# Two layer normalisations split: the mean taken off a matrix or a row, the scale applied behind the products, and the filter's input turned unnormalised

## The chip, the cores and the metric

The kernel runs on all eight cores of one Trainium2 chip, with no exchange between them. Each core works on one of two sequences (B = 2, 256 tokens of 256 features) and returns 64 of its tokens. The metric is the device time of the slowest core, in microseconds. TensorE multiplies matrices, VectorE (DVE in the rows) and ScalarE (ACT) do elementwise work, GpSimd (POOL) does some of it as well, and SyncE (SP) issues most transfers.

## The reference, cut to what matters

```python
def _layernorm(x, axis=-1, eps=1e-05):
    m = jnp.mean(x, axis=axis, keepdims=True)
    v = jnp.var(x, axis=axis, keepdims=True)
    return (x - m) / jnp.sqrt(v + eps)

x = x + _L0_xattn_ref(_layernorm(x, axis=-1), ctx_512, ...)     # stage 1: attention over 4096 rows, 16 heads
x = x + _L0_attn_ref(_layernorm(x, axis=-1), ...)               # stage 2: convolution, scan over 256 tokens, gate
x = x + _L0_ffn_ref(_layernorm(x, axis=-1), ...)                # stage 3: the filter
x = x + _L1_xattn_ref(_layernorm(x, axis=-1), ctx_512, ...)     # stage 4: attention over 4096 rows, one head
x = x + _L1_attn_ref(_layernorm(x, axis=-1), ...)               # stage 5: attention of 5 chosen queries a head
x = x + _L1_ffn_ref(_layernorm(x, axis=-1), ...)                # stage 6: 8 experts, the 2 best of each token

def _L0_ffn_ref(x, w_freq_real, w_freq_imag, bias):
    w = jax.lax.complex(w_freq_real, w_freq_imag)
    x_freq = jnp.fft.fft(x, axis=-1)
    y_freq = jnp.einsum('bnd,do->bno', x_freq, w)
    return jnp.real(jnp.fft.ifft(y_freq, axis=-1)) + bias

def _L1_ffn_ref(x, W1, W2, Wr):
    logits = jnp.einsum('btd,ed->bte', x, Wr)
    probs = jax.nn.softmax(logits / TEMPERATURE, axis=-1)
    ...
    h = jax.nn.silu(jnp.einsum('btd,efd->btef', x, W1))
    y = jnp.einsum('btef,edf->bted', h, W2)
```

The filter is linear, so the kernel makes it one 256 x 256 matrix and multiplies the normalised rows by it.

## The kernel before, in words

The kernel is one block with a program for each engine. The order on each engine is the order of the code; semaphores, waited for by hand, tie them. Tokens lie on partitions as two tiles of 128 (QT = 2), features as two halves of 128 (KF = 2). PSUM is one tensor `ps` of eight banks.

The six stages follow one another, since each needs the rows X that the one before left. Most of the span is stage 1 (scores, maxima, exponentials and values of eight pairs of heads), to about 218 us. Stage 2 is the scan: for each of 16 states TensorE broadcasts a row of B and of C, VectorE multiplies and scans, ScalarE copies the row of C to `c_bc` (line 727, a ring of two), GpSimd multiplies the states by it (line 586) and TensorE adds the products up. Its end is a product by `w_out`, a layer norm with weights (variance(2), lines 1462 and 1464), and the new X.

Stage 3, the filter, around line 1070. TensorE makes the matrix from `inverse_dft` and `uf` in bank 0, and ScalarE copies it to `m_dft` (line 734). `inverse_dft` comes by a transfer of 512 KB (line 450) that is issued when stage 1 ends. TensorE then runs ten warming products (`keep_busy(10, 3)`: products of the identity into a bank that nobody reads) and turns the normalised rows: `transpose_xn(3)` at line 814 waits for `ln_xn`. ScalarE copies the turned rows to `xnT` (`xnT_copy(3)`, line 611), TensorE multiplies them by `m_dft` into banks 1 and 2 ("y3"), and VectorE adds them to X (`add_product`, line 1348). Behind y3 TensorE has the products of weights with weights for stage 4, two more warming products and the turning of stage 4's rows.

VectorE's part of a layer norm is `variance(k, src)`: bn_stats (line 1335) and bn_aggr (line 1336) for each tile, then epsilon added (line 1338). GpSimd raises the variance to the power -1/2 (`rstd_of`, line 474), and VectorE writes xn = (X - mean) * rstd (`layernorm`, line 1344). `add_rows` (line 1469) adds a bias row to X, here the filter's.

Stage 6, the experts, has one layer norm of one tile of 128 rows, the core's 64 tokens twice: lines 1575 to 1580 on VectorE, line 602 on GpSimd. In between X's rows are copied from PSUM to `x6` (line 1578). TensorE runs `keep_busy(8, 3)` before it waits for xn6, turns it (line 1259), ScalarE copies it to `xT6` (line 784), and TensorE makes the hidden products of the first pair of experts, the router's logits, and the hidden products of the second pair. VectorE copies the logits to `r6` (line 1583), ScalarE takes their exponential, loads its table for Silu (line 787) and makes h = Silu(hidden) for each pair (line 792). TensorE turns h (line 1281) and multiplies by w2.

In stage 5 eight small products of TensorE each had a semaphore of their own or shared one of six names (`mT5_mm`, `numbers_mm`, `qsel_mm`, `ss5_ready`, `pT5_mm`, `o5_mm`, `oT5_mm`).

In matmul rows a float32 product shows as two instructions, so ten warming products are 20 rows of x20. L798 is the line of the helper `mm`.

Of the kernel before, what the change touches and what calls it, by code (L numbers as in the profile page):

```python
# [10 lines left out]
ALU = mybir.AluOpType  # L11
# [5 lines left out]
P = 128  # L17
# [54 lines left out]
def perceiver(nc, a):  # L72
    ctx = ExitStack()
    with ctx:
# [110 lines left out]
        hc = place("hc", 4, L)  # L185

# [418 lines left out]
        def _(act):  # L605
# [168 lines left out]
            act.wait_ge(s("ss5_ready"), 1)  # L774
# [5 lines left out]
            act.wait_ge(s("oT5_mm"), 1)  # L780
# [7 lines left out]
            for pr in range(EP):  # L788
                act.wait_ge(s("h_mm"), pr + 1)
                if pr >= 2:  # L790
                    act.wait_ge(s("hT_mm"), 2 * (pr - 1))
                act.activation(h6[:, pr % 2, :], ps[:, 2 * (pr % 2):2 * (pr % 2) + 2, :].rearrange("p a b -> p (a b)"),
                               ACT.Silu).then_inc(s("h_ready6"), 1)

        @block.tensor
        def _(pe):
# [13 lines left out]
            def transpose_xn(k, bank=6, between=None, whole=True):  # L810
                for h in range(QT):
                    pe.wait_ge(s("ln_xn"), QT * (TURNS[k] - 1) + h + 1)
                    for c in range(KF):
                        ins = pe.transpose(ps[:, bank + h, c * P:(c + 1) * P], xn[:, h, c * P:(c + 1) * P], ident)  # L814
# [255 lines left out]
            pe.wait_ge(s("inverse_in"), 16)  # L1070
# [4 lines left out]
            keep_busy(10, 3)  # L1075
            transpose_xn(3, whole=False)
# [133 lines left out]
            ins.then_inc(s("mT5_mm"), 1)  # L1210
# [5 lines left out]
            mm(ps[:, 7, 0:HU], ones[0:H, :], by_head[:, 0, :]).then_inc(s("numbers_mm"), 1)  # L1216
# [3 lines left out]
            ins.then_inc(s("numbers_mm"), 1)  # L1220
# [7 lines left out]
            ins.then_inc(s("qsel_mm"), 1)  # L1228
# [4 lines left out]
            ins.then_inc(s("ss5_ready"), 1)  # L1233
# [4 lines left out]
            ins.then_inc(s("pT5_mm"), 1)  # L1238
# [7 lines left out]
            ins.then_inc(s("o5_mm"), 1)  # L1246
# [5 lines left out]
            ins.then_inc(s("oT5_mm"), 1)  # L1252
# [61 lines left out]
        def _(dve):  # L1314
# [19 lines left out]
            def variance(k, src):  # L1334
                both(lambda h: dve.bn_stats(stats[:, h, :], src[:, h, :]))  # L1335
# [120 lines left out]
            for h in range(QT):  # L1456
# [7 lines left out]
            both(lambda h: dve.scalar_tensor_tensor(X[:, h, :], xn[:, h, :], rstd[:, h:h + 1], X[:, h, :],  # L1464
                                                    ALU.mult, ALU.add), ("ln_rstd", (3, 3)))
# [5 lines left out]
            layernorm(3, X)  # L1471
            add_rows(FB, 3)

# [216 lines left out]
```

## Time and profile before

| | us |
|---|---|
| median of 3 runs | 406.68 |
| lowest and highest of them | 402.63 and 408.18 |
| the profiled execution | 398.18 |
| its span on the slowest core (core 5) | 396.4 |
| spans of the eight cores | 392.5 to 396.4 |

Busy shares on core 5: TensorE 95%, VectorE 72%, ScalarE 53%, GpSimd 29%. The profiled execution is one execution, and it is shorter than each of the three runs; times of single instructions and waits come from it. A timeline row gives start, duration, engine, line, operation, what it writes and reads, how many instructions are merged in the row, and in brackets how long the engine had been idle before and what ended that.

### The profile page before, as it was taken

The numbers are of one execution on the slowest core, as the hardware profiler recorded it, in microseconds if no ns is written. First come the engines' busy times: TensorE is split into PE (matmuls) and PEld (weight loads), VectorE is DVE, ScalarE is ACT, GpSimd is POOL, SyncE is SP. The second block draws the span as 40 slices with busy tenths as digits, with TensorE's granted clock in tenths as the row PEclk, the third lists the DMA queues.
The fourth block names the chain that finished last, engine by engine and source line by source line (L and its number), as shares of the span: only waits on it lengthen the run. The fifth ranks groups of instructions, "written<-read, shape, count | busy, mean of one in ns | idle before, by whom it ended". The sixth has DMA issues, their size and how long they took to land.

```text
span 396.4 us, 7606 instructions; the slowest of 8 cores (392.5 to 396.4 us)
## 1 busy us (share of the span) xinstructions
PE 375.2 (95%) x2938; PEld 234.6 (59%) x2938; DVE 284.6 (72%) x399; ACT 211.2 (53%) x414; POOL 114.0 (29%) x156
## 2 busy tenths in 40 slices
PE   7798799999999999999999989989998999999996
PEld 5465555444555555555544764448888989873553
DVE  6568689866999999999802579976688866823331
ACT  2343568877999998989898441111205418112210
POOL 7769840267395000000000017751000007100000
PEclk9989969999999999999999999999999999999999
DMA  7758813377734799871000799004900000291000
GB/s 180 202 155 189 256 43 81 67 152 260 186 82 108 187 255 237 207 210 41 0 2 2 231 340 324 8 1 116 307 3 2 0 2 0 84 291 52 1 2 7
DMA packets 15748, 48.28 MB, mean 122 GB/s; under 512 B 3536, under 2 KB 7648, under 8 KB 14560
## 3 DMA queue, kind: packets, MB, share of 16 engines
q1 hardware_dynamic: 12128, 41.69, 37.9%
q10 hardware_dynamic: 2208, 3.64, 3.4%
q0 software_dynamic: 1376, 2.48, 2.8%
q8 instruction: 23, 0.38, 0.5%
q14 instruction: 13, 0.11, 0.1%
HBM read 37.33 MB, written 7.14 MB: 112 GB/s over the span
## 4 chain that ended last, share of the span: by engine, by line
PE 71%; DVE 11%; issue 9%; ACT 3%; DMA 2%; POOL 1%; SPq 1%; ACTq 0%; POOLq 0%; DVEq 0%
PE ps L798 69%; DVE mxp L1360 3%; DVE h_st L1445 3%; DVE ps L1439 2%; ACT probs L687 2%; DMA w_q<-in_wq_rows 2%; PE ps L1281 1%; DMA q_stack<-q_lo 1%; POOL rstd L474 1%; DVE stats L1335 1%; ACT v_all L643 0%; PE ps L814 0%; SPq L423 0%; ACT xnT L611 0%; POOL qm_lo L598 0%
## 5 line engine op out<-in xcount | busy, mean ns | idle before, releaser
L1360 DVE TENSOR_REDUCE mxp<-ps 128x2 f32<-128x1024 f32 x128 | 154.3, 1224 | 19.4 <-PE ps L798 18.4
L687 ACT ACTIVATE probs<-ps 128x512 f32<-128x512 f32 x256 | 136.4, 602 | 15.6 <-PE ps L798 6.4
L798 PEld LDWEIGHTS ps<-q_stack,k_stack 49*128 49x128 f32 x512 | 61.2, 188 | 56.8 <-ACT probs L687 47.2
L798 PE MATMUL ps<-q_stack,k_stack 49*128 49x256 f32 x512 | 92.7, 312 | 1.9 <-ACT probs L687 1.1
L798 PE MATMUL ps<-k_stack,q_stack 49*128 49x512 f32 x256 | 90.1, 459 | 4.2 <-DVE mxp L1360 2.2
L798 PE MATMUL ps<-probs,v_all 128*17 128x256 f32 x1024 | 81.3, 390 | 0.3 <-ACT probs L687 0.2
L798 PEld LDWEIGHTS ps<-k_stack,q_stack 49*128 49x128 f32 x256 | 44.0, 187 | 10.7 <-issue 5.5
L474 POOL TENSOR_TENSOR rstd<-mv,minus_half 128x2 f32<-128x2 f32 x6 | 4.4, 726 | 158.4 <-DVE mv L1338 158.4
L798 PEld LDWEIGHTS ps<-probs,v_all 128*17 128x17 f32 x1024 | 17.1, 95 | 18.3 <-issue 0.7
L586 POOL TENSOR_TENSOR hc<-h_st,c_bc 128x256 f32<-128x256 f32 x31 | 21.9, 723 | 17.1 <-DVE h_st L1445 10.7
L798 PE MATMUL ps<-hc,ident 128*128 128x256 f32 x64 | 21.3, 426 | 2.0 <-POOL hc L586 1.2
L745 ACT ACTIVATE p<-p 128x512 f32<-128x512 f32 x16 | 10.0, 632 | 22.9 <-DVE p L1504 22.9
L1445 DVE TENSOR_TENSOR_SCAN h_st<-a_dec,ps 128x256 f32<-128x256 f32 x32 | 20.2, 674 | 0.5
L1372 DVE RECIPROCAL xn<-ps 128x128 f32<-128x128 f32 x4 | 3.8, 953 | 20.8 <-PE ps L798 20.8
L798 PE MATMUL ps<-ct_raw,w_kv 128*128 128x512 f32 x32 | 17.6, 653 | 0.7 <-DMA ct_raw<-in_ctxT 0.7
L727 ACT ACTIVATE c_bc<-ps 128x256 f32<-128x256 f32 x16 | 6.0, 384 | 21.9 <-POOL hc L586 19.4
L643 ACT ACTIVATE v_all<-ps 128x512 f32<-128x512 f32 x16 | 9.6, 598 | 14.3 <-PE ps L798 14.1
L798 PE MATMUL ps<-p,ctxN 128*128 128x256 f32 x64 | 16.0, 380 | 1.2 <-ACT p L745 1.2
L798 PE MATMUL ps<-w_kv,ct_raw 128*128 128x256 f32 x64 | 16.9, 408 | 0.0
L798 PEld LDWEIGHTS ps<-hc,ident 128*128 128x128 f32 x64 | 9.8, 188 | 10.5 <-POOL hc L586 9.8
L563 POOL TENSOR_TENSOR k_hi<-k_raw,one_col 128x512 fp32r<-128x512 f32 x8 | 8.3, 1040 | 26.5 <-ACT k_raw L623 26.5
L798 PE MATMUL ps<-ident 128*128 128x128 f32 x96 | 14.0, 306 | 1.6 <-POOLq L485 1.6
(270 smaller groups left out, 575.5 us busy)
## 6 DMA issues: line engine op xcount, KB each, us to landing
w<-in_w SPq DMA_DIRECT2D x8, 2048.0 KB, 16.4
k_stack<-k_parts SPq DMA_DIRECT2D x48, 128.0 KB, 3.3
k_stack<-k_parts SPq DMA_DIRECT2D x48, 64.0 KB, 3.6
k_parts<-k_hi SPq DMA_DIRECT2D x4, 512.0 KB, 3.9
k_parts<-k_lo SPq DMA_DIRECT2D x4, 512.0 KB, 5.3
w_all<-in_packed SPq DMA_DIRECT2D x2, 1006.0 KB, 8.3
ct_raw<-in_ctxT SPq DMA_DIRECT2D x3, 512.0 KB, 9.0
k_stack<-k_hi POOLq DMA_DIRECT2D x24, 64.0 KB, 4.7
```

Source lines behind the costliest of these rows:

```text
L474: pool.tensor_tensor(rstd, mv[:, :, 1:2].rearrange("p h a -> p (h a)"), minus_half, ALU.pow).then_inc(s("ln_rstd"), 1)
L563: step(pool.tensor_tensor(k_hi[:, c, part], k_raw[:, i % 4, :], one_col.to_broadcast([P, PK]), ALU.mult))
L586: pool.tensor_tensor(hc[:, k % 4, :], h_st[:, k % 4, :], c_bc[:, n % 2, :], ALU.mult).then_inc(s("hc_ready"), 1)
L643: act.activation(v_all[:, 2 * v:2 * v + 2, :, 0:DH], ps[:, value_bank(v), :].rearrange("p (k h d) -> p k h d", k=2, d=DH), ACT.Copy).then_ ...
L687: act.activation(probs[:, g % PRING, :], ps[:, score_bank(p, st, j), :], ACT.Exp, scale=SCALE).then_inc(s("p_ready"), 1)
L727: act.activation(c_bc[:, n % 2, :], ps[:, 2 + n % 2, 0:L], ACT.Copy).then_inc(s("c_bc_ready"), 1)
L745: act.activation(p4[:, k % 4, :], p4[:, k % 4, :], ACT.Exp).then_inc(s("p4_ready"), 1)
L798: return pe.matmul(out, lhsT, rhs, start=start, stop=stop, skip_group_check=True)
L1281: ins = pe.transpose(ps[:, turned_bank(pr) + b, k * P:(k + 1) * P], h6[:, pr % 2, ft * P:(ft + 1) * P], ident)
L1360: dve.tensor_reduce(mxp[:, p % 2, :, qt, c:c + 1], ps[:, bank:bank + 2, :], AX.X, ALU.max).then_inc(s("mx_used"), 1)
L1439: dve.tensor_tensor(b_in, u, ps[:, n % 2, 0:L].unsqueeze(1).to_broadcast([P, KF, L]), ALU.mult).then_inc(s("b_used"), 1)
L1445: dve.tensor_tensor_scan(h_st[:, k % 4, :], a_dec[:, c, n:n + 1].to_broadcast([P, L]), b_in[:, c, :], 0.0, ALU.mult, ALU.add).then_inc(s(" ...
```

## The change

Three edits and one that makes room for them.

The filter. For a row x with mean m and scale r, (x - m) r M = r x (C M), where C takes the mean off each column of M. M is the product of `inverse_dft` turned and `uf`, so C M comes if each row of `inverse_dft` loses its own mean. ScalarE does that in place (`centre`): one activation with factor -1/256 and a sum that is read out as the negative mean, one that adds it. Four such pairs, one for each 128 x 256 piece, stand in the scan loop before the copies of `c_bc` for states 8 to 11. TensorE waits for them (`centred`) before it makes the matrix. It turns X itself, as soon as line 1464 has written it (that now counts `ln_xn`), without the ten warming products. VectorE makes the statistics of X, adds the bias row, and then X = y3 * rstd + X in one operation, in place of xn and of the sum.

The experts. xn6 = X - mean comes straight from PSUM behind bn_aggr. The scale is applied as the factor of the four Silus and to the router's logits.

Stage 5's small products count one semaphore, `mm5_done`, which each waiter asks for a place in their order.

```diff
@@ scalar, the scan loop
+            def centre(r, c):
+                done = 2 * (KF * r + c)
+                if done:
+                    act.wait_ge(s("centred"), done)
+                act.activation(negative, inverse_dft[:, r, c, :], ACT.Identity, scale=-1.0 / D,
+                               accum_out=negative_mean[:, r, c:c + 1]).then_inc(s("centred"), 1)
+                act.wait_ge(s("centred"), done + 1)
+                act.activation(inverse_dft[:, r, c, :], inverse_dft[:, r, c, :], ACT.Identity,
+                               bias=negative_mean[:, r, c:c + 1]).then_inc(s("centred"), 1)
+
             for n in range(NST):
+                if n == NST // 2:
+                    act.wait_ge(s("inverse_in"), 16)
+                if n >= NST // 2 and n < NST // 2 + 2 * KF:
+                    centre((n - NST // 2) // KF, n % KF)
                 act.wait_ge(s("c_ready"), n + 1)
...
@@ scalar, the experts
+                if pr == 0:
+                    act.wait_ge(s("ln_rstd"), LNS)
                 act.activation(h6[:, pr % 2, :], ps[:, 2 * (pr % 2):2 * (pr % 2) + 2, :].rearrange("p a b -> p (a b)"),
-                               ACT.Silu).then_inc(s("h_ready6"), 1)
+                               ACT.Silu, scale=rstd6).then_inc(s("h_ready6"), 1)
...
@@ tensor, the filter
-            pe.wait_ge(s("inverse_in"), 16)
+            pe.wait_ge(s("centred"), 4 * KF)
             for m in range(KF):
                 ins = passes(ps[:, 0, m * D:(m + 1) * D], [(inverse_dft[:, r, c, m * P:(m + 1) * P], uf[:, r, c, :])
                                                            for r in range(2) for c in range(KF)])
             ins.then_inc(s("late_weights"), 1)
-            keep_busy(10, 3)
-            transpose_xn(3, whole=False)
+            transpose_xn(3, whole=False, src=X)
...
@@ tensor, stage 5 (one of eight)
-            ins.then_inc(s("mT5_mm"), 1)
+            ins.then_inc(s("mm5_done"), 1)
...
@@ vector, the filter
-            both(lambda h: dve.scalar_tensor_tensor(X[:, h, :], xn[:, h, :], rstd[:, h:h + 1], X[:, h, :],
-                                                    ALU.mult, ALU.add), ("ln_rstd", (3, 3)))
+            dve.wait_ge(s("ln_rstd"), 3)
+            for h in range(QT):
+                dve.wait_ge(s("tile_step"), tiles[0] - QT + h + 1)
+                dve.scalar_tensor_tensor(X[:, h, :], xn[:, h, :], rstd[:, h:h + 1], X[:, h, :], ALU.mult, ALU.add
+                                         ).then_inc(s("ln_xn"), 1)
...
-            layernorm(3, X)
-            add_rows(FB, 3)
-
-            add_product(1, "y3_ready", (1, 2))
+            variance(3, X, ("ln_xn", [QT * (TURNS[3] - 1) + h + 1 for h in range(QT)]))
+            dve.wait_ge(s("ln_tr"), QT * TURNS[3])
+            step(dve.tensor_tensor(X, X, all_tiles(rows[:, FB, :]), ALU.add))
+            dve.wait_ge(s("ln_rstd"), 4)
+            both(lambda h: dve.scalar_tensor_tensor(X[:, h, :], ps[:, 1 + h, 0:D], rstd[:, h:h + 1], X[:, h, :],
+                                                    ALU.mult, ALU.add), ("y3_ready", (1, 2)))
...
@@ vector, the experts
             step(dve.bn_aggr(mv6, st6))
+
+            dve.tensor_scalar(xn6, ps[:, 4, 0:D], mv6[:, 0:1], None, ALU.subtract).then_inc(s("xn6_ready"), 1)
             dve.tensor_scalar(mv6[:, 1:2], mv6[:, 1:2], EPS, None, ALU.add).then_inc(s("ln_var"), 1)
             step(dve.tensor_copy(x6, ps[:, 4, 0:D]))
+
+            dve.wait_ge(s("r_mm"), 1)
             dve.wait_ge(s("ln_rstd"), LNS)
-            dve.tensor_scalar(xn6, x6, mv6[:, 0:1], rstd6, ALU.subtract, ALU.mult).then_inc(s("xn6_ready"), 1)
-
-            dve.wait_ge(s("r_mm"), 1)
-            dve.tensor_copy(r6, ps[:, 7, 0:E]).then_inc(s("r_copied"), 1)
+            dve.tensor_scalar(r6, ps[:, 7, 0:E], rstd6, None, ALU.mult).then_inc(s("r_copied"), 1)
```

TensorE's order in the filter before, around the matrix product (from `inverse_dft`) and y3 (from `m_dft`):

```order
L798 MATMUL ps<-w_all,conv 128x256 x4
L798 MATMUL ps<-uf,inverse_dft 128x256 x8
L798 MATMUL ps<-ident 128x128 x10
L814 MATMUL ps<-ident,xn 128x128 x4
L798 MATMUL ps<-m_dft,xnT 128x256 x4
L798 MATMUL ps<-w_all 128x128 x2
L798 MATMUL ps<-vecs,w_all 128x1 x2
```

The same place now (L824 is the line of the helper `mm`, L840 that of the turning):

```order
L824 MATMUL ps<-w_all,conv 128x256 x4
L824 MATMUL ps<-uf,inverse_dft 128x256 x8
L840 MATMUL ps<-ident,X 128x128 x4
L824 MATMUL ps<-m_dft,xnT 128x256 x4
L824 MATMUL ps<-w_all 128x128 x2
L824 MATMUL ps<-vecs,w_all 128x1 x2
```

The ten products of the identity are gone, and what is turned directly behind the matrix product is X, not xn.

ScalarE's order before, in the scan loop and behind it (L727 copies the row of C, L734 the matrix, L611 the turned rows):

```order
L712 ACTIVATE xnT<-ps,vecs 128x256
L727 ACTIVATE c_bc<-ps 128x256 x2
L730 ACTIVATE uf<-ps 128x1024
L727 ACTIVATE c_bc<-ps 128x256 x14
L734 ACTIVATE m_dft<-ps 128x512
L611 ACTIVATE xnT<-ps 128x2x128 x2
L737 ACTIVATE w_qk<-ps 128x258
```

Now, from the last six copies of the loop's first half on (L751 is the copy of the row of C now, L737 and L740 are the two lines of `centre`):

```order
L751 ACTIVATE c_bc<-ps 128x256 x6
L737 ACTIVATE negative,negative_mean<-inverse_dft 128x256
L740 ACTIVATE inverse_dft<-inverse_dft,negative_mean 128x256
L751 ACTIVATE c_bc<-ps 128x256
L737 ACTIVATE negative,negative_mean<-inverse_dft 128x256
L740 ACTIVATE inverse_dft<-inverse_dft,negative_mean 128x256
```

A pair of activations on the inverse table now stands ahead of each of the next four copies of c_bc (two of the four pairs are shown); the copies of m_dft and xnT behind the loop keep their order.

VectorE's order in the filter before, from the last step of stage 2 to the next statistics:

```order
L1464 SCALAR_TENSOR_TENSOR X<-xn,rstd,X 128x256 x2
L1335 BN_STATS stats<-X 128x6 x2
L1336 BN_AGGR mv<-stats 128x2 x2
L1338 TENSOR_SCALAR mv<-mv 128x2
L1344 TENSOR_SCALAR xn<-X,mv,rstd 128x256 x2
L1469 TENSOR_TENSOR X<-X,rows 128x512
L1348 TENSOR_TENSOR X<-X,ps 128x256 x2
L1335 BN_STATS stats<-X 128x6 x2
```

The same place now:

```order
L1492 SCALAR_TENSOR_TENSOR X<-xn,rstd,X 128x256 x2
L1360 BN_STATS stats<-X 128x6 x2
L1361 BN_AGGR mv<-stats 128x2 x2
L1363 TENSOR_SCALAR mv<-mv 128x2
L1501 TENSOR_TENSOR X<-X,rows 128x512
L1503 SCALAR_TENSOR_TENSOR X<-ps,rstd,X 128x256 x2
L1360 BN_STATS stats<-X 128x6 x2
```

The scaling that wrote xn is gone, the bias row follows the statistics directly, and the last step reads rstd and PSUM.

## Rows read from the trace of the kernel before

**Rows 1.** Spans and clocks of the cores, the slowest one.
```profile
core 5: 396.4 us, clock 0.985
```

**Rows 2.** Chain of waits, filter stage: start us, us, what.
```profile
273.08 0.70 POOL rstd L474
...
273.81 0.42 DVE xn L1344
...
274.28 0.45 PE ps L814 x2
...
274.75 0.39 ACT xnT L611
...
275.28 5.09 PE ps L798 x36
```

**Rows 3.** Timeline, filter stage: start us, us, engine, line, operation, [idle before <-releaser].
```profile
268.23 3.62 PE L798 MATMUL ps<-uf,inverse_dft 128*128 128x256 f32 x16
...
271.05 0.88 DVE L1464 SCALAR_TENSOR_TENSOR X<-xn,rstd,X 128x256 f32<-128x256 f32 x2 [0.26 <-POOL rstd L474]
...
271.68 2.39 PE L798 MATMUL ps<-ident 128*128 128x128 f32 x20
...
271.88 0.60 ACT L734 ACTIVATE m_dft<-ps 128x512 f32<-128x512 f32 x1 [9.88 <-PE ps L798]
...
272.84 0.17 DVE L1338 TENSOR_SCALAR mv<-mv 128x2 f32<-128x2 f32 x1
...
274.58 0.69 DVE L1469 TENSOR_TENSOR X<-X,rows 128x512 f32<-128x512 f32 x1
...
276.52 0.42 DVE L1348 TENSOR_TENSOR X<-X,ps 128x256 f32<-128x256 f32 x1 [1.25 <-PE ps L798]
```

**Rows 4.** Timeline, from the experts' normalisation to the first turning of h.
```profile
356.10 1.95 PE L798 MATMUL ps<-ident 128*128 128x128 f32 x16
...
356.76 0.18 DVE L1576 BATCH_NORM_AGGREGATE mv<-st 128x2 f32<-128x6 f32 x1
...
357.05 0.41 DVE L1578 COPY x<-ps 128x256 f32<-128x256 f32 x1
...
357.87 0.41 DVE L1580 TENSOR_SCALAR xn<-x,mv,rstd 128x256 f32<-128x256 f32 x1 [0.40 <-POOL rstd L602]
...
358.34 0.44 PE L1259 MATMUL ps<-ident,xn 128*128 128x128 f32 x2 [0.29 <-DVE xn L1580]
...
365.78 1.01 ACT L792 ACTIVATE h<-ps 128x1024 f32<-128x1024 f32 x1
...
366.96 0.85 PEld L1281 LDWEIGHTS ps<-ident,h 128*128 128x128 f32 x8 [0.81 <-ACT h L792]
```

**Rows 5.** Activations of line 753: duration ns min/median/max, starts.
```profile
L753 ACT ACTIVATE qm_hi<-q_hi,head_mask x16: 492/505/509, 329.3 to 336.3; 128x256 fp32r<-128x256 f32 x16
```

**Rows 6.** Timeline, the accumulator's read behind the softmax of stage 5.
```profile
350.58 0.19 ACT L776 ACTIVATION_READ_ACCUMULATOR p<-ps,c 80x1 f32 x1
```

**Rows 7.** Timeline of ScalarE, scan loop, one copy of c_bc.
```profile
257.84 0.38 ACT L727 ACTIVATE c_bc<-ps 128x256 f32<-128x256 f32 x1 [1.50 <-POOL hc L586]
```

**Rows 8.** The inverse table: its transfer's start (218.3) and time to landing.
```profile
L450 SPq DMA_DIRECT2D inverse_dft<-in_dft x1: 389/389/389, 218.3 to 218.3; - x1
...
DMA to landing us min/median/max: 4.9/4.9/4.9
```

**Rows 9.** ScalarE by line and form, 210 to 270 us: busy us, mean ns.
```profile
L727 ACT ACTIVATE c_bc<-ps 128x256 f32<-128x256 f32 x16 | 6.0, 384 | 21.9 <-POOL hc L586 19.4 <-PE ps L798 2.5
L702 ACT ACT_TABLE_LOAD x1 | 1.3, 1283 | 0.0
...
L712 ACT ACTIVATE xnT<-ps,vecs 128x256 f32<-128x256 f32 x2 | 0.9, 474 | 0.7 <-PE ps L798 0.6
```

**Rows 10.** Windows of core 5: us, busy (x), ..., PEclk, DMA share, GB/s.
```profile
44.00:50.00 6.00, 4.67 (x34) 3.45 (x38) 3.39 (x4) 4.43 (x10) 4.39 (x21) 1.00 0.71 238
50.00:57.00 7.00, 7.00 (x53) 3.72 (x52) 5.17 (x6) 3.88 (x8) 4.45 (x13) 0.52 0.23 61
```

More of the change, by code:

```diff
@@ L185, in perceiver @@
         hc = place("hc", 4, L)
+        negative, negative_mean = place("negative", D), place("negative_mean", 2, KF)
         yT, gate = conv, xnT
@@ L349, in wait_stack, with wait_mm5 @@
                 engine.wait_ge(s(f"ks_soft{c}"), 16 * (3 + 6 * p))
+        MM5 = {"maxima": 1, "row numbers": 2, "column numbers": 3, "queries": 4, "scores": 5, "turned": 6,
+               "outputs": 7, "heads": 8}
+        def wait_mm5(engine, product):
+            engine.wait_ge(s("mm5_done"), MM5[product])
         def units_of(un):
@@ L808, in keep_busy, with transpose_xn @@
                     mm(ps[:, bank, 0:P], ident, ident)
-            def transpose_xn(k, bank=6, between=None, whole=True):
+            def transpose_xn(k, bank=6, between=None, whole=True, src=xn):
                 for h in range(QT):
@@ L813, in transpose_xn @@
                     for c in range(KF):
-                        ins = pe.transpose(ps[:, bank + h, c * P:(c + 1) * P], xn[:, h, c * P:(c + 1) * P], ident)
+                        ins = pe.transpose(ps[:, bank + h, c * P:(c + 1) * P], src[:, h, c * P:(c + 1) * P], ident)
                     ins.then_inc(s("ln_tr"), 1)
@@ L1219, in _ @@
                 ins = mm(ps[0:HU, 0, i:i + 1], by_head[:, i, :], ones[0:H, 0:1])
-            ins.then_inc(s("numbers_mm"), 1)
+            ins.then_inc(s("mm5_done"), 1)
             project_rows(1, 1)
@@ L1227, in _ @@
                              qt == 0, qt == QT - 1)
-            ins.then_inc(s("qsel_mm"), 1)
+            ins.then_inc(s("mm5_done"), 1)
             add_bias(1, 0)
@@ L1251, in _ @@
                 ins = mm(ps[:, 0, c * P:(c + 1) * P], om5[:, c * P:(c + 1) * P], oneT)
-            ins.then_inc(s("oT5_mm"), 1)
+            ins.then_inc(s("mm5_done"), 1)
             keep_busy(3, 7)
@@ L1332, in both, with variance @@
                     tiles[0] += 1
-            def variance(k, src):
-                both(lambda h: dve.bn_stats(stats[:, h, :], src[:, h, :]))
+            def variance(k, src, ready=None):
+                both(lambda h: dve.bn_stats(stats[:, h, :], src[:, h, :]), ready)
                 both(lambda h: dve.bn_aggr(mv[:, h, :], stats[:, h, :]))
@@ L1543, in _ @@
                                   ).then_inc(s("mx5_used"), 1)
-            dve.wait_ge(s("mT5_mm"), 1)
+            wait_mm5(dve, "maxima")
             mT5 = ps[0:H, 6, 0:L]
@@ L1556, in _ @@
                                   ).then_inc(s("by_head_ready"), 1)
-            dve.wait_ge(s("numbers_mm"), 1)
+            wait_mm5(dve, "row numbers")
             dve.tensor_tensor(oneN, ps[:, 7, 0:HU].unsqueeze(1).to_broadcast([P, QT, HU]),
                               row_number.unsqueeze(2).to_broadcast([P, QT, HU]), ALU.is_equal).then_inc(s("oneN_ready"), 1)
-            dve.wait_ge(s("numbers_mm"), 2)
+            wait_mm5(dve, "column numbers")
             step(dve.tensor_copy(c5, ps[0:HU, 0, 0:2]))
@@ L1563, in _ @@
             dve.tensor_scalar(c5[:, 1:2], c5[:, 1:2], -SCALE, None, ALU.mult).then_inc(s("nm5_ready"), 1)
-            dve.wait_ge(s("qsel_mm"), 1)
+            wait_mm5(dve, "queries")
             dve.tensor_tensor(qsel, ps[:, 1, 0:KF * P].rearrange("p (c h) -> p c h", h=P)[:, :, 0:HU], bd5, ALU.mult
                               ).then_inc(s("qsel_ready"), 1)
-            dve.wait_ge(s("pT5_mm"), 1)
+            wait_mm5(dve, "turned")
             dve.tensor_copy(pT5, ps[:, 3, 0:QT * P].rearrange("p (c h) -> p c h", h=P)[:, :, 0:HU]
```

14 lines of the change are left out of this document (7 added, 7 removed).

## The prediction

> **What bounds the kernel now.** I read the spans of the cores first. Core 5 is the slowest, at 396.4 us [rows 1]; the profiled execution took 398.18 us, so 1.8 us lie outside the span. The median of the runs shown is 406.68 us. The sum below is made against the profiled execution, and its difference is carried over to the median. All eight cores run the same program, so an edit of a serial stage takes the same from each of them.
>
> Then I read the chain of waits where the change works. In the filter stage the chain goes VectorE statistics, GpSimd's power (0.70 us at 273.08), VectorE's scaling, TensorE's turning, ScalarE's copy, and then TensorE without a gap for 5.09 us from 275.28 on [rows 2]. So what starts TensorE's y3 products sets everything behind them. The timeline of that stage shows who waits: the matrix product ends at 271.85 (268.23 + 3.62), where ScalarE takes up its copy, and TensorE then fills its time with 20 warming rows until 274.07, since the normalised input xn isn't there [rows 3]. The same shape comes again ahead of the experts: VectorE's statistics, the power, xn6, and TensorE's turning at 358.34 [rows 4]. Both stages are serial; the long attention stages, in which TensorE is busy all the time, aren't touched.
>
> **Part 1, the filter.** The mean goes out of the inverse table, the scale goes to the product, and TensorE turns X itself. What the chain then is, from rows:
> - X's first half is written by 271.05 + 0.48 = 271.53 and the second by 271.93, as two overlapping operations take 0.88 us [rows 3]. TensorE's last matrix product leaves room for the next instruction at 271.68, where the first warming row stands [rows 3]. The warming products are gone, so the turning of X begins there instead of at 274.28 [rows 2].
> - ScalarE copies m_dft from 271.88 on for 0.60 us [rows 3], and only then the turned X. So its own order is what is late next: the first xnT copy can't start before 272.48. Before, the copy started at 274.75 and y3 at 275.28, that is 0.53 later [rows 2]. Now y3 starts at 272.48 + 0.53 = 273.01. That is 275.28 - 273.01 = 2.27 us earlier.
> - Is VectorE in time? Its statistics end unchanged at 272.84 + 0.17 = 273.01 [rows 3]. The bias rows follow at once and take 0.69 us [rows 3], to 273.70; the power takes 0.70 us from 273.08, to 273.78 [rows 2]. The first y3 reaches VectorE 276.52 - 275.28 = 1.24 us after its start [rows 2, 3], now at 274.25. So both are hidden, with 0.47 us to spare. The row that adds the bias costs nothing while that cover holds; it also waits for the second turning, which is done near 272.5.
> - The last step becomes multiply and add. Two such operations take 0.88 us, an add 0.42 [rows 3], so the second one passes on some 0.05 us later. Part of it may be hidden beside TensorE's own weight products; I charge the whole 0.05.
> Behind y3 TensorE's 5.09 us stay as they are [rows 2] and move as one. Part 1: -2.27 + 0.05 = -2.2 us. Bounds: -1.9 if ScalarE's copy doesn't follow at once and VectorE's extra counts twice, -2.4 if it overlaps m_dft's end.
>
> **Part 2, the centring on ScalarE.** Four visits of two activations each are put into the scan loop ahead of the c_bc copies of steps 8 to 11. A visit: two 128x256 activations at no more than 0.505 us, the row with a pointer operand [rows 5], one read of the accumulator at 0.19 [rows 6], and some 0.05 for its own wait: 1.25 us. ScalarE sits idle for 1.50 us ahead of each c_bc copy of 0.38 [rows 7], so a visit fits. Behind the visit stands that step's c_bc copy; GpSimd's product of the step waits for it, and TensorE's broadcast two steps on. As the copy starts when GpSimd ends the step two back, it has one period of 1.50 + 0.38 = 1.88 us in hand before anyone lacks it. Cost 0; with the 1.50 us used up and the cover gone it would be the overrun of four visits less 1.88. The table is there since 218.3 + 4.9 = 223.2 [rows 8], and TensorE asks for the centred one after 268. Only 8 rows more of ScalarE, 5 us, lie beside the loop.
>
> **Part 3, ahead of the experts.** Before: statistics, epsilon, copy, power, then xn6, and TensorE turns at 358.34 with 0.29 us of idle ahead of it, put down to xn6 [rows 4]. Now xn6 comes straight behind the mean: from 356.76 + 0.18 + 0.04 = 356.98 for 0.41 us, the price of the copy from the same bank [rows 4], so it is there at 357.39. That is 0.9 us earlier. But the 16 warming rows that begin at 356.10 and end at 358.05 are left in [rows 4]. A next instruction starts up to 0.17 us ahead of the end of the last (271.68 against 271.85 in rows 3), so between 357.88 and 358.05, not at 357.4; I take 357.95. So the wait for VectorE is replaced by the row of warming products: 358.34 - 357.95 = 0.39 us, not 0.9.
> Then the hidden products run as before. The scale moves into the Silu: four activations of 1.01 us [rows 4] get a pointer operand. A 128x256 activation with one takes 0.474 us, without 0.384 [rows 9], so 0.09 more. The Trainium skill has the rule that speaks against this edit (ScalarE: Activation LUTs, What ACT_TABLE_LOAD costs): each per-partition pointer operand adds about 93 ns. The trace bears it out with 90 ns, and by either the sum is the same. What that does is a matter of cover: the first Silu ends at 365.78 + 1.01 = 366.79 and TensorE takes it at 366.96 [rows 4], 0.17 us later. xn6 was taken 0.06 us after its end (357.87 + 0.41 against 358.34 in rows 4), so some 0.11 of it is free. The router's first operation, now a multiplication with a pointer in place of a copy, is ahead of that Silu on the same chain; I put 0.06 on it, as an estimate from its small size. 0.09 + 0.06 against 0.11 leaves 0.04, and I take 0.05 us. The other three Silus end long before their turning. Part 3: -0.39 + 0.05 = -0.34, bounds 0 (the Silu fully exposed and a slower PSUM read) and -0.4.
>
> **Part 4, one counter for eight products.** TensorE issues them in order and each waiter asks for its own place, so no waiter is freed later or earlier: 0, bounds -0.1 and +0.1 for eight steps that each take some hundredths.
>
> **The sum.** -2.2 + 0 - 0.34 + 0 = -2.5 us. Against the profiled execution 398.18 - 2.5 = 395.7 us; against the median 406.68 - 2.5 = 404.2 us, 0.6% less. By the bounds -1.8 to -2.9. About 2% is what a measurement of this kernel can tell from no change, so the forecast lies within it.
>
> **Rivals.**
> 1. TensorE's clock falls. The filter's warming products are gone, and TensorE now has gaps between the turning, at 272.5, and y3, at 273.0. For it: core 5 shows such a fall, 0.52 over 50 to 57 us, after a stretch in which TensorE was busy for 4.67 of 6 us [rows 10]. Against it: the gap is half a microsecond, the stage is shorter by more than the warming took away, and the warming behind it stays. The price is that of the fall seen: 7 x 0.48 = 3.4 us of full-speed time, in the next stage, where TensorE works without a gap. 404.2 + 3.4 = 407.6 us, slower than before by 0.9. It decides from a fall of 2.5 / 0.48 = 5 us on.
> The Trainium skill has the rule behind it (TensorE: Matmul & The Clock Gate, Part 1: The HAM clock gate): the idle array is gated to 1.2 GHz and activity releases it to 2.4. The trace has both levels, 1.00 and a fall to about half.
> 2. Centring holds the scan. If each change of function between Silu, Copy and Identity reloaded ScalarE's table at 1.28 us [rows 9], a visit would take 1.25 + 2 x 1.28 = 3.8 us, 2.3 over the idle time, four times 9.2, less the 1.88 in hand: +7.3 us, 411.5 us. Against it: that stretch has Silus, Copies and an Identity and only one load [rows 9].
> 3. The filter's gain is hidden. If something else than xn held y3 (the m_dft copy later than I read it, or the turned X waiting), only Part 3 would be left: 406.3 us. For it: the m_dft copy is the next in line. Against it: its end at 272.48 is 2.3 us ahead of the copy that counts now.
> 4. The warming ahead of the experts doesn't hold the turning back, as nothing needs its result, and the whole 0.9 us comes: 403.6 us. Against it: TensorE works in order.
>
> **How the numbers follow.** Forecast 0.82, rival 1 0.07, rival 2 0.02, rival 3 0.05, rival 4 0.04. The likeliest gives 404.2. The shown runs spread from 402.63 to 408.18, 4 us below and 1.5 above their median, and the profiled one lies 8.5 below; a median of as many new runs moves by a few microseconds for that alone. So the range goes from 399.0 to 408.0, which takes in rival 1 and the bounds. Faster by over 2% (under 398.5) 0.06, mostly from that spread; slower by over 2% (over 414.8) 0.02, from rivals 1 and 2 together with it; within 0.92.
>
> **What would show each step.** In the changed trace: ScalarE's first xnT copy of this stage follows m_dft's copy at once, y3 starts about 1.15 us behind the matrix product's end, and VectorE is idle for about 0.5 us ahead of the first multiply and add. In the loop the c_bc copies keep their period of 1.88 us and the last one stands where it stood. At the experts the turning stands directly behind the warming products, with xn6 done 0.5 us before. The granted clock stays at 1.00 from 265 us on. I am wrong if the stage from the matrix product to the first hidden product gives back less than 1.8 us or more than 2.9, or if the scan stage gets longer.

## The result, and the profile after

| | before | changed |
|---|---|---|
| median, us | 406.64 | 400.57 |
| lowest and highest | 400.64 and 411.54 | 395.56 and 408.69 |
| runs | 12 | 12 |

The ratio of the changed kernel to the one before is 0.989, with a 95% interval of 0.984 to 0.994; it compares only the executions in which no half of the chip ran slower at a lower clock, while the medians are over all twelve. By 0.989 that is 4.5 us faster; I had forecast 2.5 us, 0.6%, which is at the slow end of the interval. The median of 400.57 lies in the range of 399.0 to 408.0, 3.6 us below the 404.2 that I took as likeliest.

The time is that of the slowest of eight cores, and what makes a core the slowest is decided mostly in stage 1, which the change doesn't touch. The end of that stage (ScalarE's last copy of o_raw) on core 0 and then on core 1 of the changed kernel's profiled execution:

```profile
214.84 0.38 ACT L703 ACTIVATE o_raw<-ps 128x256 f32<-128x256 f32 x1 [0.75 <-PE ps L824]
```
```profile
224.34 0.38 ACT L703 ACTIVATE o_raw<-ps 128x256 f32<-128x256 f32 x1 [0.74 <-PE ps L824]
```

The two cores differ by 9.5 us there. Core 1 had run at half clock for 20 us of that stage, where core 0 had a granted clock of 1.00. Its windows (busy and count of each engine, then granted clock, DMA share, GB/s):

```profile
50.00:60.00 10.00, 10.00 (x68) 5.08 (x62) 6.86 (x6) 4.83 (x9) 4.04 (x12) 0.50 0.15 43
60.00:70.00 10.00, 10.00 (x68) 5.52 (x70) 6.13 (x7) 4.84 (x9) 0.00 (x0) 0.50 0.13 39
```

So an effect of a few microseconds is better read from stretches of each core than from the slowest core's total. I take ScalarE's copies as marks, since both kernels have them all. A stretch goes from the start of one copy to the start of the next one named, except that the scan is taken to the end of the last c_bc copy, and the filter from there. The numbers are the same on all eight cores within 0.02 us except where a spread is given.

| stretch | before | changed |
|---|---|---|
| first c_bc copy to the last (the scan) | 27.98 | 27.98; 29.2 to 29.3 on cores 1, 3 and 5 |
| last c_bc copy to w_qk's copy (end of stage 2, filter) | 17.85 | 15.47 |
| w_qk's copy to oT's (stages 4 and 5) | 74.4 to 74.9 | 74.5 to 74.9, 75.7 on cores 6 and 7 |
| of it, w_qk's copy to the next xnT copy | 0.77 | 0.80 to 0.81 |
| oT's copy to xT's (the experts' normalisation) | 4.12 | 3.60 |
| xT's copy to the end of y (the experts) | 35.11 | 35.19 |

The change's own part is -2.38 + 0.03 - 0.52 + 0.08 = -2.8 us on every core. The 0.03 us are inside stages 4 and 5, whose total takes one of two values some 0.4 us apart in both kernels, so they show only in the short stretch at its start.

Cores 6 and 7 of this execution have 0.8 to 0.9 us more in stage 4. Their granted clock is 0.81 from 309 to 313 us, with TensorE busy all that time, and it is 1.00 before and behind that. No core of the later kernels with this filter has more than 74.9 us there as long as the warming of that stage is left in, so it isn't put down to the change; what brings it about isn't shown.

The filter of the changed kernel, core 2, as a timeline:

```profile
266.62 3.62 PE L824 MATMUL ps<-uf,inverse_dft 128*128 128x256 f32 x16
...
269.38 0.88 DVE L1492 SCALAR_TENSOR_TENSOR X<-xn,rstd,X 128x256 f32<-128x256 f32 x2 [0.19 <-POOL rstd L482]
270.08 0.67 PE L840 MATMUL ps<-ident,X 128*128 128x128 f32 x4
...
270.28 0.60 ACT L758 ACTIVATE m_dft<-ps 128x512 f32<-128x512 f32 x1 [9.88 <-PE ps L824]
...
270.77 0.66 ACT L619 ACTIVATE xnT<-ps 128x256 f32<-128x256 f32 x2
...
271.25 0.68 DVE L1501 TENSOR_TENSOR X<-X,rows 128x512 f32<-128x512 f32 x1
271.30 1.97 PE L824 MATMUL ps<-m_dft,xnT 128*128 128x256 f32 x8 [0.55 <-ACT xnT L619]
271.42 1.06 POOL L482 TENSOR_TENSOR rstd<-mv,minus_half 128x2 f32<-128x2 f32 x1 [2.08 <-DVE mv L1363]
272.57 0.48 DVE L1503 SCALAR_TENSOR_TENSOR X<-ps,rstd,X 128x256 f32<-128x256 f32 x1 [0.64 <-POOL rstd L482]
```

Against [rows 3]: the warming row is gone and the turning of X stands in its place, 0.16 us before the product's modelled end. ScalarE goes from m_dft to xnT without a gap, 0.49 us after the start of the first; it used to be 2.87. y3 starts 1.02 us after m_dft's copy, where it started 3.40 after. GpSimd's power is now finished (272.48) at nearly the moment when the first y3 is (271.30 + 1.24 = 272.54), so the three engines arrive together. The profile puts VectorE's wait down to GpSimd.

What the chain is made of now, core 2, to be held against [rows 2]:

```profile
264.79 5.46 PE ps L824 x24
...
270.28 0.60 ACT m_dft L758
270.88 0.28 ACT xnT L619
271.16 0.14 issue
271.30 5.09 PE ps L824 x36
```

GpSimd, VectorE's scaling and the turning, each a link in [rows 2], have left it.

Ahead of the experts, same core, beside [rows 4]:

```profile
352.14 1.95 PE L824 MATMUL ps<-ident 128*128 128x128 f32 x16
...
353.02 0.48 DVE L1608 TENSOR_SCALAR xn<-ps,mv 128x256 f32<-128x256 f32 x1
...
353.92 0.38 PE L1284 MATMUL ps<-ident,xn 128*128 128x128 f32 x2
354.34 0.38 ACT L808 ACTIVATE xT<-ps 128x256 f32<-128x256 f32 x1 [3.22 <-PE ps L1284]
```

xn6 ends at 353.50, and the turning begins 0.42 us later, without idle time: what it stands behind is the warming.

The scan loop's ScalarE, one visit of the centring:

```profile
245.18 0.41 ACT L737 ACTIVATE negative<-inverse_dft 128x256 f32<-128x256 f32 x1
245.49 0.19 ACT L737 ACTIVATION_READ_ACCUMULATOR negative<-inverse_dft 128x1 f32 x1
245.71 0.51 ACT L740 ACTIVATE inverse_dft<-inverse_dft,negative_mean 128x256 f32<-128x256 f32 x1
246.79 0.39 ACT L751 ACTIVATE c_bc<-ps 128x256 f32<-128x256 f32 x1 [0.57 <-POOL hc L594]
```

The idle time ahead of the c_bc copy is 0.57 us in place of 1.50 [rows 7], so a visit uses 0.93 of it, and the copy comes when it came.

### The profile page after: what moved, and what is told of

Same layout as the page of the kernel before. It is cut to its first block, busy times and chain, and to the rows that moved or that the text cites. A ratio compares the mean times of both kernels' runs of the same rounds, so it can differ in the third digit from the quotient of the medians.

```text
span 400.9 us, 7579 instructions; the slowest of 8 cores (390.1 to 400.9 us)
## 1 busy us (share of the span) xinstructions
PE 380.4 (95%) x2918; PEld 237.6 (59%) x2918; DVE 284.7 (71%) x397; ACT 215.1 (54%) x426; POOL 114.4 (29%) x156
## 4 chain that ended last, share of the span: by engine, by line
PE 77%; DVE 6%; DMA 4%; POOL 4%; ACT 4%; issue 4%; SPq 1%; DVEq 0%; ACTq 0%; POOLq 0%
PE ps L824 76%; DVE h_st L1470 2%; DMA w_q<-in_wq_rows 2%; ACT probs L695 2%; DMA k_stack<-k_hi 2%; POOL k_stack L496 2%; DVE ps L1464 2%; PE ps L1306 1%; POOL k_stack L504 1%; DMA q_stack<-q_lo 1%; DVE mxp L1385 1%; POOL q_stack L530 0%; POOL hc L594 0%; DVE k_lo L1378 0%; PE ps L840 0%
## 5 line engine op out<-in xcount | busy, mean ns | idle before, releaser
L824 PEld LDWEIGHTS ps<-q_stack,k_stack 49*128 49x128 f32 x512 | 64.0, 196 | 59.5 <-ACT probs L695 49.9
L824 PE MATMUL ps<-k_stack,q_stack 49*128 49x512 f32 x256 | 94.0, 478 | 5.0 <-DVE mxp L1385 1.9
L824 PE MATMUL ps<-q_stack,k_stack 49*128 49x256 f32 x512 | 96.2, 321 | 1.9 <-ACT probs L695 1.1
L824 PE MATMUL ps<-probs,v_all 128*17 128x256 f32 x1024 | 84.5, 405 | 0.3 <-ACT probs L695 0.2
L824 PEld LDWEIGHTS ps<-k_stack,q_stack 49*128 49x128 f32 x256 | 46.1, 196 | 11.5 <-issue 5.5
L824 PEld LDWEIGHTS ps<-probs,v_all 128*17 128x17 f32 x1024 | 17.3, 96 | 19.0 <-issue 2.5
L824 PE MATMUL ps<-hc,ident 128*128 128x256 f32 x64 | 22.6, 464 | 1.7 <-POOL hc L594 1.2
L824 PE MATMUL ps<-ct_raw,w_kv 128*128 128x512 f32 x32 | 16.8, 627 | 0.5 <-DMA ct_raw<-in_ctxT 0.4
L824 PE MATMUL ps<-p,ctxN 128*128 128x256 f32 x64 | 16.0, 380 | 1.2 <-ACT p L769 1.2
L824 PEld LDWEIGHTS ps<-hc,ident 128*128 128x128 f32 x64 | 11.5, 213 | 8.9 <-POOL hc L594 6.8
L751 ACT ACTIVATE c_bc<-ps 128x256 f32<-128x256 f32 x16 | 6.0, 384 | 19.4 <-PE ps L824 11.1
L824 PE MATMUL ps<-w_kv,ct_raw 128*128 128x256 f32 x64 | 16.1, 391 | 0.0
L824 PE MATMUL ps<-w,xT 128*64 128x512 f32 x64 | 14.6, 599 | 0.5 <-ACT xT L808 0.5
```

The costliest lines, as they stand in the source:

```text
L751: act.activation(c_bc[:, n % 2, :], ps[:, 2 + n % 2, 0:L], ACT.Copy).then_inc(s("c_bc_ready"), 1)
L824: return pe.matmul(out, lhsT, rhs, start=start, stop=stop, skip_group_check=True)
```

## The experiments

The slowest core's time scatters by several microseconds from stage 1 alone, so each experiment is judged by the stretches. A second figure is shown beside them: of each execution the span of its least disturbed (shortest) core, and of these the median. It is 393.0 to 393.2 us for the kernel before (7, 13 and 23 executions on three chips) and 390.1 for the changed one (12).

**The filter's part alone.** From the changed kernel, the experts' lines as before:

```diff
-            dve.tensor_scalar(xn6, ps[:, 4, 0:D], mv6[:, 0:1], None, ALU.subtract).then_inc(s("xn6_ready"), 1)
+            dve.tensor_scalar(xn6, x6, mv6[:, 0:1], rstd6, ALU.subtract, ALU.mult).then_inc(s("xn6_ready"), 1)
...
-                               ACT.Silu, scale=rstd6).then_inc(s("h_ready6"), 1)
+                               ACT.Silu).then_inc(s("h_ready6"), 1)
```

> Only the filter's part of the change (and the one counter); the experts' normalisation is as before. Theory (the gain is two shortened serial chains, and they add): from m_dft's copy to w_qk's copy 5.6 us in place of 7.97, from oT's copy to xT's copy 4.1 as before, in all 2.4 us less. Rival (the measured 1.1% comes from something else, as a change in TensorE's clock by the warming taken away): the whole 4 to 5 us are here, and the stages outside the filter are shorter too.

Measured: the last c_bc copy to w_qk's 15.47 us, oT's copy to xT's 4.12, the experts 35.11, stages 4 and 5 74.8 to 74.9. The filter gives 2.38 us and nothing outside it is shorter. Median 404.87 (395.95 to 419.08, 4 runs), which tells nothing at this size.

**The experts' part alone**, on the kernel before:

```diff
-            dve.tensor_scalar(xn6, x6, mv6[:, 0:1], rstd6, ALU.subtract, ALU.mult).then_inc(s("xn6_ready"), 1)
+            dve.tensor_scalar(xn6, ps[:, 4, 0:D], mv6[:, 0:1], None, ALU.subtract).then_inc(s("xn6_ready"), 1)
...
-                               ACT.Silu).then_inc(s("h_ready6"), 1)
+                               ACT.Silu, scale=rstd6).then_inc(s("h_ready6"), 1)
```

> Only the experts' part of the change; filter and semaphores as before. Theory: from oT's copy to xT's copy 3.6 us in place of 4.12, and 0.1 given back behind it by the scale in Silu and the router, in all 0.4 us less. Rival (nothing of it is seen, since the warming covers it): 4.1 and 0.

Measured: 17.85 us for the filter as before, 3.61 from oT's copy to xT's and 35.19 for the experts. So 0.51 is gained and 0.08 given back, and the two parts add up to the whole. Over 4 runs the ratio was 0.989 (0.982 to 0.997) for a kernel that is 0.43 us shorter on every core by its stretches, 0.1%. The scatter of the slowest core is the likeliest reading, with an interval that doesn't hold it all: the same caution goes for the 0.989 of the whole change.

This kernel has no centring in its scan, and its scan took 29.3 us on cores 1 and 5. Core 1's windows:

```profile
240.00:242.00 2.00, 0.62 (x3) 0.57 (x4) 1.97 (x4) 1.32 (x3) 0.71 (x2) 1.00 1.01 352
242.00:244.00 2.00, 2.00 (x8) 1.35 (x7) 1.97 (x4) 0.38 (x1) 1.51 (x4) 0.74 0.95 254
244.00:246.00 2.00, 2.00 (x6) 1.12 (x5) 1.97 (x4) 0.38 (x1) 1.53 (x3) 0.50 1.03 442
```

TensorE is busy for 0.62 of 2 us at the scan's start, and then the clock falls to half. It is the same fall, worth 1.3 us, that cores 1, 3 and 5 of the changed kernel show. There too it comes at the scan's start and is over before the first centring, so the centring doesn't cause it.

**The filter's warming put back**, everything else as changed:

```diff
+            keep_busy(10, 3)
             transpose_xn(3, whole=False, src=X)
```

> The changed kernel with the ten warming products put back ahead of the turning of X. Theory (the filter's gain needs TensorE free to turn at once): the turning stands behind them, from m_dft's copy to w_qk's copy it is 7.6 to 7.8 us, only 0.2 to 0.4 less than in the kernel before. Rival (the gain comes from the scale applied behind the product, wherever the turning stands): 5.6 to 6.

Measured: last c_bc copy to w_qk's 17.43 us where the kernel before has 17.85 and the changed one 15.47. Of that, 7.55 lie behind the start of m_dft's copy. The ratio was 0.996 (0.991 to 1.001). On core 2:

```profile
272.55 2.39 PE L824 MATMUL ps<-ident 128*128 128x128 f32 x20
...
274.78 0.60 PE L840 MATMUL ps<-ident,X 128*128 128x128 f32 x4
275.20 0.66 ACT L619 ACTIVATE xnT<-ps 128x256 f32<-128x256 f32 x2 [1.85 <-PE ps L840]
```

The turning waits behind the warming. Of the filter's 2.38 us 1.96 are there only if TensorE is left free; the reordered normalisation with the warming in place gives 0.42.

**Four warming products ahead of the experts in place of eight:**

```diff
-            keep_busy(8, 3)
+            keep_busy(4, 3)
```

> The changed kernel with 4 warming products ahead of the experts' turning in place of 8. Theory (with xn6 straight behind the mean the warming is what the turning waits for): xn6 ends 0.06 us before the turning, which comes 0.36 us earlier; from oT's copy to xT's copy 3.2 to 3.3 us in place of 3.6. Rival (something else holds it, or the clock falls in the gap): 3.6, or a granted clock below 1.00 in the expert stage.

Measured: oT's copy to xT's 3.30 us, 0.30 less, the experts 35.19 as in the changed kernel. TensorE now waits 0.37 us, and for xn6 (core 2):

```profile
350.85 1.05 PE L824 MATMUL ps<-ident 128*128 128x128 f32 x8
...
351.73 0.48 DVE L1608 TENSOR_SCALAR xn<-ps,mv 128x256 f32<-128x256 f32 x1
...
352.27 0.44 PE L1284 MATMUL ps<-ident,xn 128*128 128x128 f32 x2 [0.37 <-DVE xn L1608]
```

The warming was what the turning waited for. The median of the 5 runs is 405.61 us, which tells nothing at this size; the shortest core's is 390.0.

**More work in the centring.** Two, and in a second kernel four, activations whose result isn't used stand ahead of each of the four:

```diff
+                for i in range(2):
+                    act.activation(negative, inverse_dft[:, r, c, :], ACT.Identity, scale=-1.0 / D
+                                   ).then_inc(s("extra"), 1)
+                    act.wait_ge(s("extra"), 2 * (done // 2) + i + 1)
```

> The changed kernel with two more activations, each waited for, ahead of each of the four centrings; their result isn't used. A visit of 0.94 us becomes about 1.9, 0.4 over the 1.50 us of idle time that a c_bc copy had ahead of it. Theory (each copy has one period of 1.88 us in hand): four overruns come to 1.5 us, below that, and from the first c_bc copy to the last it is 27.98 us as before. Rival (the overrun of every visit is paid): 29.5.

> The same with four more activations: a visit of about 2.8 us, 1.3 over the idle time, four times 5.1. Theory (one period of 1.88 us in hand): the scan is longer by 5.1 - 1.9 = 3.2 us, 31.2 from the first c_bc copy to the last. Rival (every overrun is paid): 33.1; rival (ScalarE is off the path altogether): 27.98.

Measured with two: 27.96 to 27.99 us on all cores. A visit's period becomes 2.10 us, 0.22 over 1.88, and ScalarE has no idle time left in four of them. The fourth visited copy comes 0.88 us late, and the next is back in its place, with 0.63 us of idle time ahead of it in place of 1.50. So the loss is taken up within one period and nothing is lost.

With four, core 1, from the first visited copy on:

```profile
249.36 0.36 ACT L755 ACTIVATE c_bc<-ps 128x256 f32<-128x256 f32 x1
...
252.36 0.36 ACT L755 ACTIVATE c_bc<-ps 128x256 f32<-128x256 f32 x1
...
258.38 0.64 ACT L755 ACTIVATE c_bc<-ps 128x256 f32<-128x256 f32 x2
260.32 0.38 ACT L755 ACTIVATE c_bc<-ps 128x256 f32<-128x256 f32 x1 [1.30 <-POOL hc L594]
```

A period is 3.00 us, 1.12 over 1.88, and the fourth visited copy is 4.5 us late. The copy at 260.32, the fourteenth, starts 26.45 us behind the first where it started 23.82 behind: 2.63 late, which is 4.5 less the one period of 1.88 in hand. It is so on all six cores without a clock fall at the scan's start. Both rivals fall, since they ask for 4.5 and 0 there.

The whole loss is another matter. The last copy ends 3.7 us late, where I had expected 3.2, and m_dft's copy comes 2.7 to 4.2 us late. The last c_bc copy now waits for TensorE, not for GpSimd, and what goes beyond 2.6 comes with a fall of TensorE's clock. Core 4:

```profile
253.00:256.00 3.00, 2.08 (x7) 0.96 (x8) 2.93 (x6) 2.84 (x8) 1.41 (x2) 1.00 0.00 0
256.00:259.00 3.00, 2.27 (x6) 1.27 (x7) 2.48 (x5) 1.65 (x6) 1.59 (x3) 0.72 0.01 3
259.00:262.00 3.00, 3.00 (x8) 1.90 (x8) 1.69 (x3) 0.68 (x2) 2.55 (x4) 0.50 0.00 0
262.00:265.00 3.00, 3.00 (x8) 1.94 (x7) 2.23 (x5) 0.38 (x1) 1.45 (x2) 0.50 0.00 0
```

TensorE gets less to do while ScalarE holds the copies up, and then its clock falls to half for some 10 us. All eight cores of this kernel have that fall at the scan's end, and no core with two extra activations has it. So a visit that overruns its cover can cost more than the overrun. The centring as it is stays far from that.

**Silu without the scale** (the hidden layer is then that of rows that aren't scaled):

```diff
-                               ACT.Silu, scale=rstd6).then_inc(s("h_ready6"), 1)
+                               ACT.Silu).then_inc(s("h_ready6"), 1)
```

> The changed kernel with the scale left out of the four Silus (the hidden layer is then that of rows that aren't scaled). Theory (the pointer operand adds 0.09 us to the first Silu, which is bare by then): from xT's copy to the start of the first turning of h 8.15 us in place of 8.24. Rival (the router's first operation alone gives the 0.1 back): 8.24 stays.

Measured on core 2: xT's copy at 359.39, first turning of h at 367.54, 8.15 us; the changed kernel has 354.34 and 362.57, 8.23. The experts take 35.11. So the 0.08 us given back go with the Silu's pointer, which takes it from 1.01 or 1.02 to 1.11 us. They come to light because the router's chain ahead of it is 0.11 us later as well and has used up the 0.11 of cover; by that sum either alone would have stayed hidden, and for the router alone this run shows it.

**No warming in stages 3 to 6.** The changed kernel without its `keep_busy` calls of 2, 10, 4, 3 and 8 products:

> The changed kernel without any warming products in stages 3 to 6 (2, 10, 4, 3 and 8 of them removed). Theory of the clock (the gaps that warming filled make it fall): a granted clock below 1.00 in stage 4, 5 or 6 on most cores, and the experts' stage, 30 us at full speed, longer by 3 us or more. Rival (the gaps are too short to matter, and the warming is only in the way): clock 1.00 from the filter to the end, oT to xT 3.0 to 3.3 us, and 0.4 to 1.0 us less in all than the changed kernel.

Measured: 415.22 us (6 runs) against 404.83 (7). Stages 4 and 5 take 76.5 to 79.4 us, 78.3 or more on six of the cores, from oT's copy to xT's it is 3.3 to 4.0, and the experts take 36.9 to 37.6. By these stretches the kernel is 4 to 6 us longer than the changed one on every core; the shortest core's median is 394.2. The rest of the slowest core's excess isn't explained by them. Core 3's windows:

```profile
321.00:324.00 3.00, 0.42 (x2) 0.39 (x3) 2.13 (x9) 0.00 (x0) 0.69 (x1) 0.74 0.00 0
324.00:327.00 3.00, 2.95 (x9) 2.15 (x8) 0.58 (x1) 0.77 (x2) 0.00 (x0) 0.50 0.00 0
...
357.00:360.00 3.00, 1.89 (x6) 0.82 (x8) 0.94 (x4) 0.38 (x1) 0.55 (x1) 0.50 0.00 0
360.00:363.00 3.00, 3.00 (x8) 0.71 (x6) 0.00 (x0) 0.00 (x0) 0.00 (x0) 0.50 0.00 0
```

The clock falls to 1.2 GHz at the start of stage 5, behind a stretch in which TensorE did next to nothing, and again ahead of the experts, where the hidden products then run at half speed. The first rival of my prediction is a real mechanism of this kernel. It just doesn't start from the filter's gap: up to there this kernel is the changed one. All five groups of warming products were taken out at once, so which of them is needed isn't shown.

**The filter's matrix in halves.** Made in banks 0 and 3, each copied when it is done:

```diff
             for m in range(KF):
-                ins = passes(ps[:, 0, m * D:(m + 1) * D], [(inverse_dft[:, r, c, m * P:(m + 1) * P], uf[:, r, c, :])
-                                                           for r in range(2) for c in range(KF)])
-            ins.then_inc(s("late_weights"), 1)
+                passes(ps[:, 3 * m, 0:D], [(inverse_dft[:, r, c, m * P:(m + 1) * P], uf[:, r, c, :])
+                                           for r in range(2) for c in range(KF)]).then_inc(s("m_made"), 1)
...
-            act.activation(m_dft.rearrange("p c d -> p (c d)"), ps[:, 0, :], ACT.Copy).then_inc(s("m_ready"), 1)
+            for m in range(KF):
+                act.wait_ge(s("m_made"), m + 1)
+                act.activation(m_dft[:, m, :], ps[:, 3 * m, 0:D], ACT.Copy).then_inc(s("m_ready"), 1)
```

> The changed kernel with the filter's matrix made in two banks and copied in two halves, the first while TensorE still makes the second. Theory (m_dft's copy, then the copy of the turned X, are what y3 waits for now): behind the last product ScalarE has 0.38 us to copy in place of 0.60, and y3 starts 0.2 us earlier; from the last c_bc copy to w_qk's copy 15.25 us in place of 15.47. Rival (GpSimd's power and VectorE hold the stage's end): 15.4 or more, with VectorE idle for GpSimd ahead of the first multiply and add.

Measured: 15.25 us. The matrix copy that y3 waits for is shorter by 0.22 us (0.38 in place of 0.60), and y3 is earlier by as much (core 2):

```profile
271.79 0.38 ACT L759 ACTIVATE m_dft<-ps 128x256 f32<-128x256 f32 x1 [1.34 <-PE ps L825]
272.07 0.66 ACT L619 ACTIVATE xnT<-ps 128x256 f32<-128x256 f32 x2
...
272.59 1.97 PE L825 MATMUL ps<-m_dft,xnT 128*128 128x256 f32 x8 [0.34 <-ACT xnT L619]
...
272.92 1.06 POOL L482 TENSOR_TENSOR rstd<-mv,minus_half 128x2 f32<-128x2 f32 x1 [2.08 <-DVE mv L1363]
274.07 1.07 DVE L1503 SCALAR_TENSOR_TENSOR X<-ps,rstd,X 128x256 f32<-128x256 f32 x2 [0.64 <-POOL rstd L482]
```

VectorE's first multiply and add does wait for GpSimd now, from 273.83, when y3 is there, to 274.07. It makes that up at the second tile, since the next statistics start 2.47 us behind y3's start as in the changed kernel, and TensorE's own products set the end of the stretch.

**Both, the halves and four warming products:**

> The matrix in halves and 4 warming products ahead of the experts in place of 8. Theory: both gains add, 0.2 + 0.3 us, 3.3 us less than the kernel before in the stages from the scan on; by that the ratio to the kernel before is 0.992, and its interval takes in 0.99 to 1. Rival (the measured ratio of 0.989 for the change is the stages' own): 0.988 or less.

Measured: 15.25, 3.30 and 35.19 us, so 3.3 us less than before on every core, and a shortest core of 389.7 us, 3.5 below. By the slowest core it is 402.57 us (12 runs) against 405.63 (23), ratio 0.999 (0.990 to 1.009), which doesn't tell it from no change.

**The changed kernel again:**

> The changed kernel once more, unaltered. Theory (2.8 us are the change's own, and what was measured above that is the scatter of stage 1, where cores lose some microseconds of clock in one run and not in another): from the last exponential to the end 2.8 us less on every core, and a ratio around 0.993. Rival (the change also shortens stage 1 or makes clock falls rarer): a ratio of 0.989 again, and the end of stage 1 earlier than before on the median core.

Measured: 403.93 against 405.63 us, ratio 0.994 (0.984 to 1.004). The shortest core's median is 390.45 against 393.2, 2.75 us less, which is the 2.8 of the stretches. Stage 1 ends between 214.9 and 225.4 us, at 218.6 on the median core; it was 217.7 before and 217.6 in the first trace of the changed kernel. So the traces don't show the shorter stage 1 that the rival would need. The first measurement's excess over 2.8 us hasn't come again; that it was the luck of stage 1 is the likeliest reading, but with intervals this wide the slowest core can't prove it.

## Why the prediction was right or wrong

- **The filter, -2.27 + 0.05.** It is -2.38 + 0.03. The chain is the one I drew: m_dft's copy, the first xnT copy, y3. I took ScalarE to begin the second copy at the end of the first, and it begins 0.11 us ahead of it, which was my bound; y3 starts 1.06 us behind the matrix product's end, not 1.15. The heavier last step was charged 0.05 and costs 0.03: stage 4's first xnT copy starts 0.80 to 0.81 us behind w_qk's in the changed kernel, its repeat and the filter's part alone, and 0.77 to 0.78 in the kernel before and the experts' part alone.
- **VectorE in time with 0.47 us to spare.** Wrong in size. I took GpSimd's power at 0.70 us from [rows 2], where VectorE stood still beside it. Now VectorE adds the bias row at that time and the power takes 1.06. The cover was 0.06 us, not 0.47; with the matrix in halves it is gone.
- **The centring costs nothing.** Right, and for the reason given: two more activations lost nothing, and with four the fourteenth copy was late by the overrun less the one period in hand. That a longer overrun would also bring TensorE's clock down wasn't in my price. A visit costs 0.93 us of idle time, not 1.25, because its first activation has no pointer operand and takes 0.41 us in place of 0.505, and because neighbouring activations overlap.
- **The experts, -0.39 + 0.05.** It is -0.52 + 0.08. That warming products, not VectorE, hold the turning was right and is shown by taking four of them away. Both terms were mis-sized. The turning starts 1.78 us after the first warming product, not 1.85, which makes 0.46, and xT's copy comes 0.05 us sooner behind a turning that didn't have to wait (0.42 against 0.47). On the other side the Silu's 0.09 and the cover of 0.11 were as read, and the router's first operation does take 0.06 us more; but it also starts 0.06 later behind xT's copy, which makes 0.11 to 0.12 in place of 0.06.
- **One counter for eight products.** No cost is seen: stages 4 and 5 take 74.4 to 74.9 us with the old names (experts' part alone) as with the counter.
- **The rivals.** The clock doesn't fall behind the filter. It does where all the warming goes, and stages 4 and 5 then lose 1.7 to 4.6 us, where I had priced one fall at 3.4; the mechanism was real and only the place was wrong. The centring doesn't load a table. The filter's gain wasn't hidden. The turning does stand behind the warming.
- **The signs I had set.** Two of them didn't hold to the letter. The granted clock didn't stay at 1.00 behind 265 us on cores 6 and 7 (0.81 for some 4 us, almost 40 us behind the filter), and the scan was longer on cores 1, 3 and 5, by a clock fall that comes ahead of the centring and also in a kernel without it. And -2.38 + 0.03 - 0.52 = -2.87 us stand just inside the 2.9 that I had set as a limit.
- **The total.** 2.5 us was forecast and 2.8 is the change's own. The 4.5 us of the measured ratio hold, by what the stretches show, some 1.7 us that aren't. The range of 399.0 to 408.0 us would have held the unchanged kernel's 406.64 too, so that the median fell into it bears nothing out; the stretches do.

## What to carry to other kernels

Applying a layer norm's scale behind the product, and its mean in the weights, takes statistics, power and scaling out of a serial chain, but the gain comes only as far as the engine that should start earlier is free: here four fifths of it hung on ten filler products in front of the turning. Filler that keeps the clock up is worth its place while it covers a wait, so when a wait is shortened, shorten the filler by as much, and not everywhere to nothing. Work put into an engine's idle time is free up to what its followers have in hand. Where the slowest of several cores is the metric and an early stage scatters by more than the effect, compare stretches between marks that both kernels have.

## What the runs showed of the hardware

- GpSimd's power of a 128x2 tile took 0.69 us with VectorE idle, 0.86 beside two scalar_tensor_tensor operations, and 1.06 beside an addition of 128x512.
- Two ScalarE operations in a row overlap by about 0.1 us: the copy behind m_dft's 0.60 us began 0.49 us after it. The Trainium skill states the overlap (ScalarE: Activation LUTs, What ACT_TABLE_LOAD costs: back-to-back ones overlap by about 93 ns), and this row agrees with 0.11. Part 1 would have been 0.1 us nearer with it.
- A stretch in which TensorE worked for about 0.6 of 2 us at the scan's start was followed by half clock on some cores and not on others, in kernels with the same order of work; where it came it cost up to 1.3 us.
- When TensorE was given less to do in the scan's second half (2.08 of 3 us busy, with four extra activations a visit), half clock followed on all eight cores for some 10 us.
- On two cores of one execution the granted clock stood at 0.81, between the two levels, for some 4 us with TensorE busy throughout, and stages 4 and 5 took 75.7 us where the other cores had 74.5 to 74.9.
